# Decoder layer on one core: tile stage in finer steps, three sums for batch 0, TensorE sums for the last two tiles, and a reordered front and end of batch 0

## The chip, the cores and the metric

One core of a Trainium2 chip runs the kernel. The time is device microseconds of one launch; the median of the runs counts. A profile of one launch shows what each engine did: PE (TensorE matmul; PEld is its weight load), DVE (VectorE), ACT (ScalarE), POOL (GpSimd), SP (SyncE, which here only starts DMAs). "q" behind an engine's name is its DMA-issuing side.

## The reference, cut to what matters

The inputs are `x` (2 batches x 512 tokens x 128), a text context (2 x 77 x 128) and weights, all float32.

```
h   = layernorm(x);  q, k, v = h Wq, h Wk, h Wv
a   = softmax(q) D**-0.5 @ (softmax(k, over tokens)^T v)
x1  = x + layernorm(h + a Wo + bo) gamma + beta          # linear attention
h1  = layernorm(x1)
rho = sum_d w_d tanh(ctx Ws + h1 W + b)                   # 512 x 77 scores
x2  = x1 + tanh(..Wcw) h1 + tanh(..Wcb), from softmax(rho) ctx
h2  = layernorm(x2);  top 2 of 8 experts by h2 gate_w + gate_b
y_e = silu(((h2 w1+b1) * (h2 w2+b2)) wg + bg) w3 + b3     # 128->256->256->128
out = x2 + sum over the two experts of prob * y_e
```

## The kernel before, in words

Each engine has one hand-written instruction list; semaphores join them, so a wait holds everything behind it on its engine. A stage number or name such as `attention(b, "AT")` or `cross_end(b, 9)` is a step that appears in the lists of several engines.

1. Front: batch 0's attention, on all engines, with extra transposes on PE (`keep_clock`, L635 with `ident`). After batch 0's `FT` is there, the scores begin.
2. Scores, 40 groups (20 per batch, four text rows each, 128x512 a row): DVE adds three rows (`add_row`, L995), ACT adds and squashes the fourth (L544) and applies tanh to the other three (L548), PE multiplies by `w` (`score_group`, L699). A ring of 8 groups lies between them. In batch 0's 20 groups, batch 1's attention is put between rows (`attention_dve`, `attention_pe`). In batch 1's 20 groups, batch 0's end is (`end_dve`, `end_pe`, `end_act`): softmax over the scores, x2, norm, gate, ranks, slots. `N0` is the first group of batch 1. The last step writes `slot` (L1100).
3. Dispatch: POOL scatters the rows of batch b (with token number and probability) to DRAM `sent[b]` in expert order with 8 indirect DMAs (`scatter`, L443); SP loads them back as `hs` (L348) in tiles of 128 rows, 15 tiles a batch: 8 home tiles, one per expert, and 7 overflow tiles whose weights SP copies to `over_w` (L363, `ring<-wall`).
4. Tile stage, 30 tiles. For tile n PE does `tile_up(n+1)` (L784), the transpose `tile_hT(n+2)` (L635), `tile_down(n-1)` (L805), `tile_gate(n)` (L794); DVE does `tile_z` (L1143) and the copy `tile_hT` (L1152); ACT does `silu_part` (L592), `up_part` (L583), `y_part` (L602). Batch 1's end is put between them by tile number: `chain_pe` ahead of `tile_down`, `chain_z` between `tile_z` and `tile_hT` on DVE, `chain_hT` behind it, `chain_silu` and `chain_y` on ACT.
5. Combine: POOL adds tile i of batch b with an indirect accumulating DMA to one of two DRAM sums, `total[b][i % 2]` (`combine`, L455). One sum starts with x2 and biases (`start_rows`, L353), the other with zeros. A combine waits for the one before on the same sum to land. At the end of a batch SP copies the odd sum to `out` (L367) and POOL adds the even one to it by an accumulating DMA (`add_even`, L465).

POOL's list in the tile stage, in order: `scatter(0)`, then `combine(0, i)` for 15 tiles with `rstd_of` ahead of i = 3, `copy_rows(1)` ahead of 4 and `scatter(1)` ahead of 6, `add_even(0)`, 15 combines of batch 1, `add_even(1)`.

```
                turn, side = divmod(i, 2)
                ...
                if positive(turn):
                    pool.wait_ge(combined[b][side], 16 * turn)
```

Of the kernel before, what the change touches and what calls it, by code (L numbers as in the profile page):

```python
# [42 lines left out]
BY_ACT = 1  # L43


def decoder_layer_program(nc, x, ctx, q_mask, Wq, Wk, Wv, Wo, bo, gamma, beta, Ws, W, w, xb, Wcw, bcw,
# [14 lines left out]
    for kind in [(k, b) for b in range(B) for k in ("in", "attn", "x")] + [("ffn", b) for b in range(B)]:  # L61
        LN[kind] = len(LN)
# [13 lines left out]
    with ExitStack() as stack:  # L76
# [73 lines left out]
        rstd = sb("rstd", [P, C])  # L150

# [55 lines left out]

        hT = sb("hT", [P, 2, P])
# [3 lines left out]

        sent = [nc.dram_tensor(f"sent{b}", [NT * P, ROW], F32, kind="Internal").ap() for b in range(B)]
        total = [[nc.dram_tensor(f"total{b}_{i}", [L + P, D], F32, kind="Internal").ap() for i in range(2)]
                 for b in range(B)]

# [9 lines left out]
        combined = [[sem(f"combined{b}_{i}") for i in range(2)] for b in range(B)]  # L226
        over_w_in = [[sem(f"over_w_in{b}_{k}") for k in range(OVER)] for b in range(B)]
        odd_copied = [sem(f"odd_copied{b}") for b in range(B)]
# [3 lines left out]
        route_ready, pad_ready, second_rows = (  # L232
            sem(n) for n in ("route_ready", "pad_ready", "second_rows"))
# [4 lines left out]
            "centred", "rhoT", "exp_in", "wsbs_pre", "x2", "h2", "h2T", "dtop", "probs", "used", "slot", "owner",  # L238
            "over_cols", "z", "hT", "we", "weT", "start")}
# [6 lines left out]
            "rho", "h2T", "gate", "rank", "hT", "up", "g", "y", "over_cols", "weT", "b3")}  # L246
# [41 lines left out]
        hT_bank, y_bank, g_bank = bank[4], bank[5], bank[6]  # L288
        SPLIT = 3
# [11 lines left out]
        def _(sp):  # L301
# [12 lines left out]
            sp.dma_start(ctx_sb[:], ctx.rearrange("b t d -> t b d")).then_inc(ctx_in, 16)  # L314
            for i, m in enumerate((bo, gamma, beta)):
# [4 lines left out]
            for b in range(1, B):  # L320
                load_x(b)

# [14 lines left out]
            for b in range(B):  # L337
# [4 lines left out]
                sp.dma_start(total[b][1].rearrange("(c p) d -> p c d", p=P),  # L342
                             zeros.broadcast_to([P, C + 1, D])).then_inc(pads_stored, 16)

            for b in range(B):
                sp.wait_ge(scattered[b], 16 * TOPK * C)
                for i, tiles in enumerate((slice(0, SPLIT), slice(SPLIT, NT))):
# [3 lines left out]

                sp.wait_ge(v["start"], b + 1)
                sp.dma_start(total[b][0][0:L].rearrange("(c p) d -> p c d", p=P), start_rows[:, b])\  # L353
                    .then_inc(start_stored[b], 16)
                sp.wait_ge(v["owner"], 2 * (b + 1))
                if b == 0:
                    sp.wait_ge(t["rho"], B * GROUPS)
                    sp.wait_ge(weights_in, 16 * 4 * E)
                for k in range(OVER):
                    e = sp.value_load(owner[0:1, b, k:k + 1], min_val=0, max_val=E - 1)  # L360
                    if b > 0:
                        sp.wait_ge(t["y"], (b - 1) * NT + E + k + 1)
                    sp.dma_start(over_w[:, k, :], wall[:, bass.ds(e * WCOL, WCOL)]).then_inc(over_w_in[b][k], 16)  # L363
            even, odd = 16 * ((NT + 1) // 2), 16 * (NT // 2)
            for b in range(B):
                sp.wait_ge(combined[b][1], odd)
                sp.dma_start(out[b], total[b][1][0:L]).then_inc(odd_copied[b], 16)  # L367
# [4 lines left out]
        def _(pool):  # L372
# [9 lines left out]
            def rstd_of():  # L382

                nonlocal ln
                pool.wait_ge(var_ready, ln + 1)
                nc.gpsimd.tensor_tensor(rstd[:], var_eps[:], minus_half[:], ALU.pow)\  # L386
                    .then_inc(rstd_ready, 1)
                ln += 1

            def attention_rows(b):  # L390

                pool.wait_ge(ln_rows_in, 16 * 3)
                pool.wait_ge(v["h0"], b + 1)
                nc.gpsimd.tensor_tensor(h0bo[:], h0[:, b],
                                        ln_rows[:, 0:1, :].broadcast_to([P, C, D]), ALU.add)\
                    .then_inc(pool_rows, 1)
                nc.gpsimd.tensor_tensor(xbeta[:], x_sb[:, b * C:(b + 1) * C, :],
# [36 lines left out]
            def scatter(b):  # L434

                pool.wait_ge(pads_stored, 16 * 3 * B)
# [10 lines left out]
            def combine(b, i):  # L447

                turn, side = divmod(i, 2)
# [10 lines left out]
            def add_even(b):  # L460


# [789 lines left out]
```

## Time and profile before

| | us |
|---|---|
| median of 3 runs | 240.24 |
| lowest and highest | 238.63, 246.47 |
| the profiled execution, its own time | 239.78 |
| its span in the trace | 238.0 |

The trace's times run from the start of the span; 1.78 us of the profiled execution's own time lie outside it.

### The profile page before, as it was taken

Reading aid. Unit: us, or ns where it says so; the run is one execution under the profiler, and the core shown is the slowest. Engines: PE = TensorE matmul, PEld = TensorE weight load, DVE = VectorE, ACT = ScalarE, POOL = GpSimd, SP = SyncE. Lnnn points to the kernel's source line nnn. Section 1 sums busy time; section 2 is a strip of 40 time slices with the busy share of each in tenths; the row PEclk is TensorE's granted clock in tenths of the full one; section 3 lists DMA queues with packets and bytes.
Section 4 is the critical chain, followed back from the end, with each engine's and each line's share of the span. In section 5 each row is a group of like instructions: output and inputs, shape, how many; then the busy total and the mean of one; then the engine's idle time right before and its main releaser. Section 6 shows DMA issues by size and latency. Waiting matters only on the chain.

```text
span 238.0 us, 3836 instructions
## 1 busy us (share of the span) xinstructions
PE 176.4 (74%) x1268; PEld 121.9 (51%) x1268; DVE 136.1 (57%) x492; ACT 140.0 (59%) x266; POOL 89.0 (37%) x90
## 2 busy tenths in 40 slices
PE   7859898848966784977969578699999999950000
PEld 7549675302100210514317468689999999940000
DVE  2648899899899799696706556834342424200000
ACT  2230047988999979799935844834666665630000
POOL 3441370021000001208710273477622736587730
PEclk9999999985879687587599999999999999995555
DMA  4799808900000000001157981121899435233332
GB/s 121 157 257 303 272 2 207 256 9 1 0 3 0 0 0 0 3 1 34 34 142 274 374 253 14 12 46 60 203 389 388 86 66 66 26 33 33 33 66 44
DMA packets 27168, 25.38 MB, mean 107 GB/s; under 512 B 2143, under 2 KB 24797, under 8 KB 27117
## 3 DMA queue, kind: packets, MB, share of 16 engines
q1 hardware_dynamic: 21277, 21.24, 28.8%
q0 software_dynamic: 5296, 3.65, 12.1%
q10 hardware_dynamic: 576, 0.26, 0.4%
q8 instruction: 10, 0.16, 0.3%
q14 instruction: 9, 0.07, 0.1%
HBM read 9.62 MB, written 7.39 MB: 71 GB/s over the span
## 4 chain that ended last, share of the span: by engine, by line
PE 38%; DVE 25%; ACT 12%; POOL 11%; issue 7%; DMA 5%; POOLq 0%; DVEq 0%
PE bank L784 9%; PE bank L794 9%; ACT ring L548 6%; DVE ring L995 6%; PE bank L699 5%; PE bank L805 5%; POOL total L455 5%; POOL sent L443 4%; PE bank L635 4%; ACT ring L544 3%; DVE stats L901 2%; POOL rstd L386 2%; DMA total<-shared 1%; DMA shared<-in_x_dram 1%; DMA shared<-sent 1%
## 5 line engine op out<-in xcount | busy, mean ns | idle before, releaser
L455 POOL DMA_INDIRECT total<-shared x30 | 46.6, 1554 | 46.1 <-ACT shared L602 24.4
L699 PE MATMUL bank<-ring,w_pad 128*32 128x512 f32 x308 | 52.9, 776 | 14.0 <-ACT ring L548 13.9
L548 ACT ACTIVATE ring<-ring 128x1536 f32<-128x1536 f32 x38 | 56.0, 1473 | 4.6 <-DVE ring L995 4.5
L995 DVE TENSOR_SCALAR ring<-FT,txtT 128x512 f32<-128x512 f32 x114 | 50.1, 500 | 0.5 <-PE bank L699 0.4
L386 POOL TENSOR_TENSOR rstd<-var_eps,minus_half 128x4 f32<-128x4 f32 x8 | 9.5, 1189 | 69.6 <-DVE var_eps L906 69.6
L699 PEld LDWEIGHTS bank<-ring,w_pad 128*32 128x32 f32 x308 | 8.6, 126 | 45.1 <-ACT ring L548 33.6
L544 ACT ACTIVATE ring<-FT,txtT 128x512 f32<-128x512 f32 x40 | 28.2, 710 | 0.0
L1152 DVE COPY hT<-bank 128x128 f32<-128x128 f32 x30 | 8.6, 288 | 33.0 <-PE bank L635 33.0
L443 POOL DMA_INDIRECT sent<-hrow,slot x16 | 18.4, 1152 | 14.7 <-DVE slot L1100 10.1
L602 ACT ACTIVATE shared<-bank,shared 128x128 f32<-128x128 f32 x30 | 11.0, 368 | 15.5 <-PE bank L805 15.5
L784 PE MATMUL bank<-hT,wall 128*128 128x128 f32 x128 | 17.2, 277 | 3.1 <-DVE hT L1152 3.1
L635 PE MATMUL bank<-ident 128*128 128x128 f32 x136 | 18.3, 301 | 1.5 <-POOL ident L378 1.5
L635 PEld LDWEIGHTS bank<-ident 128*128 128x128 f32 x136 | 17.7, 158 | 2.1 <-POOL ident L378 1.5
L794 PE MATMUL bank<-shared,wall 128*128 128x128 f32 x128 | 17.1, 277 | 2.0 <-DVE shared L1143 2.0
L784 PEld LDWEIGHTS bank<-hT,wall 128*128 128x128 f32 x128 | 15.6, 192 | 4.3 <-DVE hT L1152 4.3
L794 PEld LDWEIGHTS bank<-shared,wall 128*128 128x128 f32 x128 | 15.6, 192 | 2.4 <-DVE shared L1143 2.4
L592 ACT ACTIVATE s<-bank,cols 128x128 f32<-128x128 f32 x32 | 10.0, 364 | 9.1 <-PE bank L794 9.0
L784 PE MATMUL bank<-hT,ring 128*128 128x128 f32 x112 | 14.9, 276 | 0.0
L794 PE MATMUL bank<-shared,ring 128*128 128x128 f32 x112 | 14.8, 275 | 0.0
L635 PE MATMUL bank<-ident,shared 128*128 128x128 f32 x54 | 12.1, 278 | 3.6 <-DMA shared<-sent 1.7
L583 ACT ACTIVATE x2b<-bank,cols 128x128 f32<-128x128 f32 x32 | 10.0, 370 | 7.2 <-PE bank L784 7.2
L784 PEld LDWEIGHTS bank<-hT,ring 128*128 128x128 f32 x112 | 13.6, 192 | 0.1
(183 smaller groups left out, 251.5 us busy)
## 6 DMA issues: line engine op xcount, KB each, us to landing
ring<-wall SPq DMA_DIRECT2D x14, 640.0 KB, 5.6
wall<-in_L_ffn_w_dram SPq DMA_DIRECT2D x24, 128.0 KB, 4.7
wall<-in_L_ffn_wg_dram SPq DMA_DIRECT2D x8, 256.0 KB, 4.3
sent<-pad_row SPq DMA_DIRECT2D x2, 975.0 KB, 7.4
shared<-sent SPq DMA_DIRECT2D x2, 780.0 KB, 5.7
total<-pad_row SPq DMA_DIRECT2D x2, 320.0 KB, 5.6
shared<-in_x_dram SPq DMA_DIRECT2D x2, 256.0 KB, 3.9
total<-start_rows SPq DMA_DIRECT2D x2, 256.0 KB, 5.9
```

Source lines behind the costliest of these rows:

```text
L386: nc.gpsimd.tensor_tensor(rstd[:], var_eps[:], minus_half[:], ALU.pow)\
L443: nc.gpsimd.indirect_dma_start(out=sent[b], out_offset=bass.IndirectOffsetOnAxis(ap=slot[:, b, k, c:c + 1], axis=0), in_=hrow[:, b, k, c, ...
L455: nc.gpsimd.indirect_dma_start(out=total[b][side], out_offset=bass.IndirectOffsetOnAxis(ap=hs[:, b, i, TOK:TOK + 1].bitcast(U32), axis=0), ...
L544: last = nc.scalar.activation(ring[:, slot, i, :], FT[:, b, :], ACT.Tanh, bias=txtT[:, b * T + t0 + i:b * T + t0 + i + 1])
L548: last = nc.scalar.activation(ring[:, slot, 0:n - BY_ACT, :], ring[:, slot, 0:n - BY_ACT, :], ACT.Tanh)
L602: nc.scalar.activation(ys[:, i, :], y_bank[:, 0:D], ACT.Copy, scale=hs[:, b, i, PROB:PROB + 1]).then_inc(a["y"], 1)
L635: return nc.tensor.transpose(out_ap, in_ap, ident[0:k, 0:k])
L699: mm = nc.tensor.matmul(bank[7][q * QW:(q + 1) * QW, :], w_pad[:, QW - 1 - row:2 * QW - 1 - row], ring[:, slot, i, :], start=(row == 0), s ...
L784: mm = nc.tensor.matmul(acc[:, c * P:(c + 1) * P], weights(n, which * FF + c * P, P), hT[:, n % 2, :], start=True, stop=True)
L794: mm = nc.tensor.matmul(g_bank[:, c * P:(c + 1) * P], weights(n, GATE + k * FF + c * P, P), z[:, n % 2, k, :], start=(k == 0), stop=(k == ...
L805: mm = nc.tensor.matmul(y_bank[:, 0:D], s[:, n % 2, k, :], weights(n, DOWN + k * D, D), start=(k == 0), stop=(k == FC - 1))
L995: ins = nc.vector.tensor_scalar(ring[:, slot, i, :], FT[:, b, :], txtT[:, b * T + t0 + i:b * T + t0 + i + 1], None, ALU.add)
```

## The change

- Front. Batch 1's input is loaded five DMAs earlier on SP; its norm's statistics are made right behind batch 0's first norm, in buffers of their own (`moments_in1`, `var_in1`, `rstd_in1`), and applied after batch 0's step `C`; POOL's rows for it (`attention_rows(1)`) move ahead of two `rstd_of`, into the unused `start_rows`. PE takes blocks of h0 and h1 one by one as DVE finishes them. PE does `WvWo` and `AT` ahead of `qE`. The mask is scaled later.
- Batch 0's end. Its steps come one to three groups earlier, `norm_stats` and the slots are steps of their own, ACT's tanh of step 3 goes between L544 and L548, and from group N0 + 10 on DVE adds all four rows, so that ACT does one tanh of 128x2048 a group.
- Tile stage. Batch 1's end is in smaller steps at three places of a tile on PE and two on DVE; `hT`'s copy comes ahead of the steps `"max"` and 2. POOL's `rstd_of`, `copy_rows(1)` and `scatter(1)` come before combines 1, 3 and 5. SP loads batch 1's slots after its first weight copy. SP's waits are one per copy.
- Sums. Batch 0 has three DRAM sums, batch 1 two. The last two tiles of batch 1 aren't combined by POOL: PE multiplies their rows by a 0/probability matrix `match` (built by DVE from token numbers) into PSUM. The sums are loaded to SBUF, added by DVE and stored to `out` by SP; `add_even` and the copy of the odd sum are gone.

The diff, cut to its core:

```diff
+SUMS = (3, 2)
+LAST = 2
...
+        def rows_by_act(g):
+
+            return 0 if g >= GROUPS + 10 else BY_ACT
...
-        end_pe = {N0 + 6: [6], N0 + 7: [7], N0 + 9: [9], N0 + 11: [10], N0 + 12: [11, 12]}
-        end_act = {N0 + 3: [1], N0 + 5: [3], N0 + 10: [7]}
-        end_dve = {(N0 + 7, 0): [0], (N0 + 7, 2): ["max"], (N0 + 9, 2): [2], (N0 + 10, 2): [4], (N0 + 12, 0): [5],
-                   (N0 + 13, 0): [6], (N0 + 14, 0): [7], (N0 + 14, 2): ["used", 8], (N0 + 15, 0): [9, "we", "owner"],
-                   (N0 + 15, 2): [10], (N0 + 16, 2): [11], (N0 + 18, 1): [12]}
+        end_pe = {N0 + 5: [6, 7], N0 + 7: [9], N0 + 11: [10], N0 + 12: [11, 12]}
+        end_act = [{N0 + 3: [1], N0 + 9: [7]}, {N0 + 4: [3]}]
+        end_dve = {(N0 + 7, 0): [0], (N0 + 7, 2): ["max"], (N0 + 8, 1): [2, "sums"], (N0 + 9, 0): [4, "stats"],
+                   (N0 + 10, 1): [5], (N0 + 11, 0): [6], (N0 + 12, 0): [7, "used"], (N0 + 12, 2): [9, 8, "slots"],
+                   (N0 + 13, 0): ["we", "owner"], (N0 + 14, 0): [10], (N0 + 15, 2): [11], (N0 + 17, 1): [12]}
...
-        chain_pe = {4: [6], 5: [7], 6: [9], 8: [10], 9: [11], 10: [12]}
-        chain_z = {0: ["max"], 1: [2], 4: [6], 5: [7], 8: [10], 9: [11], 10: [12]}
-        chain_hT = {2: [4], 3: [5], 5: ["used"], 6: [8, 9, "we", "owner"]}
-        chain_silu, chain_y = {1: [1]}, {2: [3], 5: [7]}
-        RSTD_AT, ROWS_AT, SCATTER_AT = 3, 4, 6
+        chain_pe = [{0: [0], 5: [6], 6: [9], 8: [10]}, {5: [7], 8: [11]}, {8: [12]}]
+        chain_act = [{1: [1], 6: [7]}, {}, {2: [3]}]
+        chain_dve = [{2: ["sums"], 3: [4], 5: [5], 6: [7, "used"], 8: [10, 11], 9: [12]},
+                     {0: ["max"], 1: [2], 3: ["stats"], 5: [6], 6: [8, 9, "slots"], 7: ["we", "owner"]}]
+        RSTD_AT, ROWS_AT, SCATTER_AT = 1, 3, 5
+        LOAD_AT = 8
+        TOKENS_AT, FIRST_SUM_AT, MATCH_AT = 20, 25, 26
...
+            def load_sums(b):
+                sp.wait_ge(start_stored[b], 16)
+                for i in range(SUMS[b]):
+                    sp.wait_ge(combined[b][i], 16 * len(range(i, SUMMED[b], SUMS[b])))
+                    rows_of = start_rows[:, b] if i == 0 else hrow[:, b, i - 1, :, 0:D]
+                    sp.dma_start(rows_of, total[b][i][0:L].rearrange("(c p) d -> p c d", p=P)).then_inc(sums_in[b], 16)
...
+            for k in range(OVER):
+                copy_weights(0, k)
+            for i in range(E, NT):
+                copy_weights(1, i - E)
+                if i == LOAD_AT:
+                    load_slots(1)
+            store_start(1)
             for b in range(B):
...
+                load_sums(b)
+                store_rows(b)
...
-                turn, side = divmod(i, 2)
+                turn, side = divmod(i, SUMS[b])
...
+            pool.wait_ge(t["rho"], B * GROUPS)
+            nc.gpsimd.iota(token_i, pattern=[[1, L]], base=0, channel_multiplier=0).then_inc(tokens_ready, 1)
+            for i in range(SUMMED[0]):
...
+            for i in range(SUMMED[1]):
                 combine(1, i)
-            add_even(1)
...
             attention(0, "kE")
-            attention(0, "qE")
             pe.wait_ge(v["cols"], 1)
...
+            attention(0, "AT")
+            attention(0, "qE")
             pe.wait_ge(v["WvWo"], 1)
-            attention(0, "AT")
             attention(0, "C")
...
+            def tile_sum(n):
+
+                b, i = divmod(n, NT)
+                j = i - SUMMED[b]
+                pe.wait_ge(v["match"], 1)
+                pe.wait_ge(a["y"], n + 1)
+                for c in range(C):
+                    mm = nc.tensor.matmul(sum_bank[j][:, c * P:(c + 1) * P], match[:, j, c * P:(c + 1) * P], ys[:, i, :],
+                                          start=True, stop=True)
+                mm.then_inc(t["sum"], 1)
...
+            def add_sums(b):
+
+                dve.wait_ge(sums_in[b], 16 * SUMS[b])
+                for i in range(1, SUMS[b]):
+                    ins = nc.vector.tensor_tensor(start_rows[:, b], start_rows[:, b], hrow[:, b, i - 1, :, 0:D], ALU.add)
+                    if i + 1 < SUMS[b] or b + 1 == B:
+                        link(ins)
+                return ins
...
+                if n == TOKENS_AT:
+                    dve.wait_ge(tokens_ready, 1)
+                    link(nc.vector.tensor_copy(token_f, token_i))
+                if n == FIRST_SUM_AT:
+                    add_sums(0).then_inc(v["rows"], 1)
+                if n == MATCH_AT:
+                    match_last()
+            add_sums(1)
```

## Rows read from the trace of the kernel before

**Rows 1.** Windows: PE, PEld, DVE, ACT, POOL busy (count), PE clock, DMA share, GB/s.

```profile
90.00:100.00 10.00, 7.56 (x36) 2.98 (x36) 8.29 (x29) 9.41 (x10) 2.76 (x2) 0.62 0.01 2
...
125.00:165.00 40.00, 32.36 (x275) 29.82 (x275) 23.47 (x101) 23.46 (x62) 18.72 (x16) 1.00 0.48 152
165.00:213.00 48.00, 46.57 (x410) 45.82 (x408) 16.68 (x60) 29.26 (x96) 26.05 (x18) 1.00 0.61 156
```

**Rows 2.** Timeline of the tail: start, us, engine, line, work, idle before.

```profile
208.42 0.37 ACT L602 ACTIVATE shared<-bank,shared 128x128 f32<-128x128 f32 x1 [0.28 <-PE bank L805]
...
213.06 0.37 ACT L602 ACTIVATE shared<-bank,shared 128x128 f32<-128x128 f32 x1 [0.80 <-PE bank L805]
...
227.04 1.54 POOL L455 DMA_INDIRECT total<-shared  x1 [0.42 <-issue]
228.33 0.52 SPq L367 DMA_DIRECT2D out_dram<-total  x1
231.73 0.91 POOL L465 DMA_DIRECT2D out_dram<-total  x1 [3.16 <-DMA out_dram<-total]
```

**Rows 3.** Timeline of POOL, tile stage.

```profile
155.33 1.00 POOL L443 DMA_INDIRECT sent<-hrow,slot  x1 [0.30 <-issue]
...
165.57 1.59 POOL L455 DMA_INDIRECT total<-shared  x1 [0.30 <-issue]
...
195.92 0.96 POOL L465 DMA_DIRECT2D out_dram<-total  x1 [3.11 <-DMA out_dram<-total]
```

**Rows 4.** Line L455 in all; last, DMA issues of 172 to 182 us and median landing.

```profile
  DMA total<-shared: 12.5, 5
...
DMA to landing us min/median/max: 3.2/3.3/8.5
...
total<-shared POOLq DMA_INDIRECT x3, 7.8
```

**Rows 5.** Timeline of PE, tile stage.

```profile
124.10 0.30 PE L635 MATMUL bank<-ident,shared 128*128 128x128 f32 x1 [1.69 <-DMA shared<-sent]
...
125.04 1.07 PE L699 MATMUL bank<-ring,w_pad 128*32 128x512 f32 x8
...
135.25 1.16 PE L784 MATMUL bank<-hT,wall 128*128 128x128 f32 x8 [2.82 <-DVE hT L1152]
...
141.04 1.16 PE L794 MATMUL bank<-shared,wall 128*128 128x128 f32 x8 [1.73 <-DVE shared L1143]
...
152.09 0.71 PE L805 MATMUL bank<-wall,s 128*128 128x128 f32 x4 [1.84 <-ACT s L592]
```

**Rows 6.** Timeline of all engines, tile stage.

```profile
130.70 1.28 ACT L555 ACT_TABLE_LOAD   x1
...
153.24 0.17 DVE L1100 CAST slot<-slot_f 128x8 uint32<-128x8 f32 x1
```

**Rows 7.** Timeline of all engines, front.

```profile
18.67 1.12 DVE L958 SCALAR_TENSOR_TENSOR shared<-bank,rq,shared 128x128 f32<-128x128 f32 x4 [1.31 <-PE bank L676]
...
31.03 4.39 DVE L995 TENSOR_SCALAR ring<-FT,txtT 128x512 f32<-128x512 f32 x4
31.26 1.39 POOL L394 TENSOR_TENSOR shared<-shared,ln_rows 128x512 f32<-128x512 f32 x1 [1.30 <-DVE shared L913]
```

**Rows 8.** Timelines of PE, DVE and ACT, batch 0's end.

```profile
93.50 1.93 PE L699 MATMUL bank<-ring,w_pad 128*32 128x512 f32 x8 [0.92 <-ACT ring L548]
...
106.05 0.17 DVE L1100 CAST slot<-slot_f 128x8 uint32<-128x8 f32 x1
...
115.56 2.06 DVE L995 TENSOR_SCALAR ring<-FT,txtT 128x512 f32<-128x512 f32 x5
...
119.64 1.47 ACT L548 ACTIVATE ring<-ring 128x1536 f32<-128x1536 f32 x1
```

**Rows 9.** Groups by form, DVE and ACT: busy us, mean ns.

```profile
L1004 DVE COPY rhoT<-bank 128x512 f32<-128x512 f32 x2 | 1.4, 692 | 1.9 <-PE bank L699 1.9
...
L544 ACT ACTIVATE ring<-FT,txtT 128x512 f32<-128x512 f32 x40 | 28.2, 710 | 0.0
```

More of the change, by code:

```diff
@@ L237, in decoder_layer_program @@
             "cols", "WvT", "WvWo", "txt", "h0", "neg_kmax", "neg_qmax", "kE", "AT", "C", "h1", "added",
-            "centred", "rhoT", "exp_in", "wsbs_pre", "x2", "h2", "h2T", "dtop", "probs", "used", "slot", "owner",
-            "over_cols", "z", "hT", "we", "weT", "start")}
+            "centred", "mask", "rhoT", "exp_in", "wsbs_pre", "x2", "h2", "h2T", "dtop", "probs", "used", "slot", "owner",
+            "over_cols", "z", "hT", "we", "weT", "start", "match", "rows", "att", "first")}
         copied = {n: sem("copied_" + n) for n in ("h0T", "qET", "h1T", "FT")}
@@ L471, in _ @@
             rstd_of()
+            rstd_of(var_in1, rstd_in1)
             attention_rows(0)
@@ L497, in _ @@
                 combine(0, i)
-            add_even(0)
-            for i in range(NT):
+            for i in range(SUMMED[1]):
                 combine(1, i)
-            add_even(1)
         @block.scalar
@@ L542, in tanh_group @@
                     act.wait_ge(t["rho"], g - RING + 1)
-                for i in range(n - BY_ACT, n):
+                for i in range(n - by_act, n):
                     last = nc.scalar.activation(ring[:, slot, i, :], FT[:, b, :], ACT.Tanh,
                                                 bias=txtT[:, b * T + t0 + i:b * T + t0 + i + 1])
-                if n > BY_ACT:
+                for stage in end:
+                    cross_end(0, stage)
+                if n > by_act:
                     act.wait_ge(v["added"], adds_done(g))
-                    last = nc.scalar.activation(ring[:, slot, 0:n - BY_ACT, :], ring[:, slot, 0:n - BY_ACT, :],
+                    last = nc.scalar.activation(ring[:, slot, 0:n - by_act, :], ring[:, slot, 0:n - by_act, :],
                                                 ACT.Tanh)
@@ L621, in _ @@
                     silu_part(n - 1)
-                for stage in chain_silu.get(n, []):
+                for stage in chain_act[0].get(n, []):
                     cross_end(1, stage)
@@ L627, in _ @@
                     y_part(n - 1)
-                for stage in chain_y.get(n, []):
+                for stage in chain_act[2].get(n, []):
                     cross_end(1, stage)
@@ L914, in norm_apply @@
                                                    rstd[:, c:c + 1], ALU.subtract, ALU.mult)
+                    if block_done is not None:
+                        last.then_inc(block_done, 1)
                 return last
@@ L1022, in cross_end @@
                             .broadcast_to([P, C, TP]), ALU.mult)
-                    link(last)
+                    last.then_inc(v["att"], 1)
+                if stage == "sums":
+                    dve.wait_ge(v["att"], b + 1)
                     link(nc.vector.tensor_reduce(sums[:].rearrange("p k c -> p (k c)"),
@@ L1037, in cross_end @@
                     last.then_inc(v["x2"], 1)
+                if stage == "stats":
                     dve.wait_ge(v["x2"], b + 1)
@@ L1209, in _ @@
             for g in range(GROUPS + 1, B * GROUPS):
-                for i in range(GROUP - BY_ACT):
+                for i in range(GROUP - rows_by_act(g)):
                     for stage in end_dve.get((g, i), []):
@@ L1218, in _ @@
                 tile_z(n)
-                for stage in chain_z.get(n, []):
+                for stage in chain_dve[0].get(n, []):
                     cross_end(1, stage)
@@ L1222, in _ @@
                     tile_hT(n + 2)
-                for stage in chain_hT.get(n, []):
+                for stage in chain_dve[1].get(n, []):
                     cross_end(1, stage)
+                if n == TOKENS_AT:
[6 more added lines that the diff above has]
+            add_sums(1)
+            for j in range(LAST):
+                dve.wait_ge(t["sum"], j + 1)
+                more = sum_bank[j][:, :].rearrange("p (c d) -> p c d", c=C)
+                ins = nc.vector.tensor_tensor(start_rows[:, 1], start_rows[:, 1], more, ALU.add)
+                if j + 1 < LAST:
+                    link(ins)
+            ins.then_inc(v["rows"], 1)
 _INS = ["x", "ctx_1024", "mask_BxS2_ik0", "L0_attn_Wq", "L0_attn_Wk", "L0_attn_Wv", "L0_attn_Wo",
```

181 lines of the change are left out of this document (111 added, 70 removed).

## The prediction

> **What bounds the kernel now.** I read the chain of waits first, then windows, then the timelines of the stretches in which the chain changes engine.
>
> The tail. The last tile's `y_part` is done at 213.4, the span ends at 238.0, and PE has nothing to do in between [rows 2]. In it POOL starts a combine every 2.0 us: the last `y_part` starts come 2.32 apart (208.42 and 213.06 for two tiles), yet the last combine starts at 227.04. POOL is seven tiles behind. After it the odd sum's copy (228.33) and the accumulating store (231.73 to the end, 6.3) follow [rows 2]. So 24.6 of 238 us are POOL's backlog and the closing copies.
>
> Where the backlog arises. `scatter(1)` takes from 155.33 to 165.57, 10.2 us; `add_even(0)` holds POOL for 4.1 [rows 3]. A combine costs POOL 1.54, with its gap 1.84; five times, 12.5 us in all, it stood waiting for an earlier combine to land, which normally takes 3.3 and took 7.8 while the 640 KB weight copies ran [rows 4].
>
> The tile stage itself is PE's from 165 on (46.57 busy of 48) but not before (32.36 of 40) [rows 1]. The gaps are four large ones: 1.69 for the first slots, then 2.82, 1.73 and 1.84 where batch 1's chain holds DVE or ACT [rows 5]. The first two come about since DVE waits for ACT's exp ahead of `hT`'s copy, and ACT reloads a table for 1.28 [rows 6].
>
> Ahead of it the order is ACT's: groups of 0.61 + 1.37 us (durations of 0.71 and 1.47 overlap) [rows 8, 9]. PE's first tile transpose is at 124.10, 17.9 us after `slot`, and the last tanh ends at 121.1 [rows 5, 8]. In the front, four DVE adds last 4.39 us while POOL makes batch 1's rows [rows 7]; undisturbed five take 2.06 [rows 8].
>
> **Front.** Moving batch 1's norm and POOL's rows away clears that stretch: four adds cost 1.7 instead of 4.4, 2.7 less. The reordered PE steps (AT ahead of qE) spare about 0.8 on the way to L958, which PE now ends 1.31 late [rows 7], and the block-wise handover about 0.4 more. Against this: DVE waits for batch 1's input and makes its statistics (1.5) ahead of `neg_kmax`. Its cost lies between 0 and 1.5; the DMA moves five places forward, so I take 0.5. PE's `keep_clock(36)` is not shortened, so PE can't follow DVE's full gain. I take 2.0 for the front, between 0.5 and 3.5.
> A rule bears on this: the Trainium skill, GPSIMD Engine Reference, section Specifications, says that GpSimd shares SBUF interfaces with VectorE and contends with DVE instructions that use both ports or read two SBUF tensors. By it the moved POOL rows would slow other DVE steps instead, L965 and L973, up to the same 2.7; the row at 31.03 agrees that an add suffers. By the page alone the front would give about nothing and the end be 219.
>
> **Batch 0's end.** `slot` comes about three groups earlier in DVE's list, at 1.98 a group nearly 6; but PE's gate matmuls and the score groups stay in order, so I count 2.5 beside the front's 2.0: slot at 101.7. With the unchanged 17.9 the first slots are there at 119.6 instead of 124.1. ACT saves one 128x512 pass (0.61) and pays for 512 more elements in the other (1.37 less 0.61 over 1024 elements, 0.38): 0.23 a group, 2.3 in ten groups. DVE gains ten adds of 0.41, 4.1 us [rows 8], just where it also has the chain. Nearest bounds: ACT-bound, the last tanh ends at 121.1 - 2.0 - 2.3, 116.8; DVE-bound, all 4.1 minus the front's 2.0 lands on the end, 123. I take 119, and the tile stage starts 5.0 earlier (range 2 to 8).
>
> **Tile stage.** `hT`'s copy is no longer behind the wait for exp, so `tile_up(3)` doesn't wait: the 2.82 shrink to the 1.1 of up and transpose gained, since `tile_down(1)` still waits for ACT's table reload. The 1.73 goes, because `norm_stats` comes behind the tile's copy, and its follow-on waits with it. The step with the slots is still one piece on DVE (an estimate: some 20 small operations of about 0.2, like the one at 153.24 [rows 6], 3.8 us with the tile's own) against PE's 2.8 of queued work, so about half of the 1.84 stays. With small gaps: 4.5 (range 1 to 6). `slot` of batch 1 then comes 5.0 + 3.7 earlier, at 144.7.
> The two `tile_sum` (4 matmuls each) and the copies at the end lie in parallel with the last combine; the int-to-float copy, two `match` operations of 0.5 and two adds of 0.7 at tiles 20 to 26 fall on a DVE that is busy 16.68 of 48 [rows 1]; they cost nothing unless a tile's slack of 1.4 is exceeded, up to 1.
> Last `y_part` but two then: 208.42 - 9.5 + 0.37, 199.3.
>
> **POOL.** `rstd_of` now stands ahead of combine 1 and waits until 134; behind it are combines 1 to 4, free before 144.7. `scatter(1)`: 144.7 to 155. Then ten combines of batch 0 and thirteen of batch 1. Three sums let three be in flight: 7.8/3 is 2.6 at worst, 1.84 at best. At 1.97 each, 22 starts later is 198.5, so POOL just catches up with tile 27's y at 199.3. Three other waits were weighed. SP's start store stands behind the last weight copy, about 167, and lands by 174 at most, when batch 1's first combine is due. Batch 1's slots are asked for at 157 and needed by PE at 162. `add_sums(0)` stands in DVE's list at tile 25, near 190; the sums are in SBUF by 182. Behind it are `tile_z` and `tile_hT`, so PE would wait for it too.
>
> **The end.** Combine 27 starts at 199.5, lands 3.3 later [rows 4], the sums are loaded in 3.4 plus 0.5 for the second DMA (228.33 to 231.73 is such a copy), three DVE steps of 0.7 (128x512 from PSUM: 692 ns [rows 9]; one reads SBUF alone), the store and the end as now 6.3 [rows 2]: 199.5 + 3.3 + 3.9 + 2.1 + 6.3 = 215.1. The store from SBUF to `out` isn't in the old trace: the nearest landings are 3.4 (that copy) and 7.8 (under load) [rows 2, 4], so the end lies between 213 and 217 in the span; the old end of 6.3 is between them and holds the program's own end too. With the 1.78 outside the span, 216.9: 217 beside the profiled execution's 239.78, which is 0.5 below the median of 240.24. 217 stands for the median too.
>
> **Rivals.**
> 1. Combines still wait for landing. The weight copies fall on the same 20 us in which POOL catches up. If landing stays 7.8, eight combines take 2.6: 0.63 x 8, 5 us later: 222. For it: 12.5 us of such waits now. Against: the copies are issued one per tile. The Trainium skill, DMA: Bandwidth & Descriptors, section Issuing engines are not separate DMA queues, says that all issuers' DMAs interleave on the same 16 DMA engines; the 7.8 beside 3.3 agrees.
> 2. DVE bounds batch 0's end, and the tile stage starts hardly earlier: 221 to 222. For it: DVE 8.29 busy of 10 there [rows 1], 4.1 more to do. Against: a ring of eight groups.
> 3. The finer steps don't do what they say: ACT's table reloads and PE's in-order waits keep batch 1's chain as long. Then only the earlier start remains: 217 + 4.5, 221.5. Two of these three together: 226.
> 4. Slower than before: PE falls to its lower clock in the tile stage. A score group took 1.07 at a granted clock of 1.00 and 1.93 in a stretch of 0.62 [rows 1, 5, 8]; a tile of 2.32 would cost some 1.9 more. From 12 of the 30 tiles on, the 23 us are gone; with all, 217 + 57 = 274. Against: the clock was 1.00 in both windows of the stage, across gaps of 2.8 [rows 1, 5], and the change makes the gaps smaller.
>
> **How the numbers follow.** Forecast, 213 to 220: 0.50. Rival 1: 0.17, rival 2 or 3 alone: 0.17, two together: 0.08, rival 4: 0.03; better than the forecast, near 211: 0.05. The range leaves out rival 4 and the far ends: 211 to 227. A difference of 2% is about what can be told here. Faster by more holds in all cases but rival 4: 0.96; within 2%: 0.02; slower: 0.02.
>
> **What would show it.** Front: adds at FT of 0.4 us, FT about 1 us earlier. Batch 0: `slot` near 102, first transpose of tiles near 119. Tile stage: no wait over 2 us on PE, batch 1's slot near 145. POOL: its last combine within 2 us of the third last y. End: 15 to 16 us from that combine's start. I'd be wrong if POOL's last combine came over 4 us late, or if PE's first tile were later than 122.

## The result, and the profile after

| | before | after |
|---|---|---|
| median, us | 240.29 (4 runs) | 228.36 (4 runs: 227.12 to 233.15) |
| profiled execution, its own time | 239.78 | 227.12 |
| its span | 238.0 | 225.4 |

The ratio is 0.952, with a 95% interval of 0.944 to 0.961: faster, by 12 us and not by the 23 forecast. 228.4 also lies 1.4 above the range. The ratios leave out runs that took over 1.5% longer than the fastest of the same kernel; the medians and ranges have all of them.

In the changed kernel the scatter is L490, the combine L502, DVE's row adds L1068, `slot` L1179, the score group L744, the tile transposes L680, `y_part` L645 (the last two tiles L648), `add_sums` L1219, the adds of PE's own sums L1339, the loads of the sums L395, the store to `out` L399.

First the front and batch 0's end, all engines; they answer to [rows 7] and [rows 8].

```profile
28.23 0.69 ACT L573 ACTIVATE FT<-bank,cols 128x512 f32<-128x512 f32 x1 [1.22 <-PE bank L731]
...
29.03 1.67 DVE L1068 TENSOR_SCALAR ring<-FT,txtT 128x512 f32<-128x512 f32 x4 [3.02 <-ACT FT L573]
...
97.63 0.17 DVE L1179 CAST slot<-slot_f 128x8 uint32<-128x8 f32 x1
```

The four adds take 1.67 us, as expected, and `slot` is there at 97.63: 8.4 us earlier than before, where 4.5 were forecast (2.5 beside the front's 2.0). Up to here the change does better than predicted. Now POOL's timeline behind it (start, us, engine, line, work, idle before), then DVE's over the same time:

```profile
98.69 1.11 POOL L490 DMA_INDIRECT sent<-hrow,slot  x1 [8.01 <-DVE slot L1179]
100.10 2.43 POOL L490 DMA_INDIRECT sent<-hrow,slot  x1 [0.30 <-issue]
...
104.36 8.84 POOL L490 DMA_INDIRECT sent<-hrow,slot  x1 [0.30 <-issue]
113.51 0.96 POOL L490 DMA_INDIRECT sent<-hrow,slot  x1 [0.30 <-issue]
```

```profile
104.85 2.84 DVE L1068 TENSOR_SCALAR ring<-FT,txtT 128x512 f32<-128x512 f32 x7
107.62 1.11 DVE L1196 SCALAR_TENSOR_TENSOR start_rows<-bank,wsbs,x 128x128 f32<-128x128 f32 x4
108.66 4.42 DVE L1068 TENSOR_SCALAR ring<-FT,txtT 128x512 f32<-128x512 f32 x11
```

One of the eight scatters holds POOL for 8.84 us, where the next four take 0.96 each. It ends at 113.20; DVE's eleven adds in a row end at 113.08. The eight take 19.6 us together (98.69 to 118.26), before they took 12.8. The window of the long one (PE, PEld, DVE, ACT, POOL, clock, DMA share, GB/s):

```profile
104.96:113.08 8.12, 7.49 (x48) 2.41 (x48) 8.12 (x22) 7.38 (x5) 8.12 (x1) 0.79 0.00 0
```

DVE is busy all of it and the DMA engines none: no memory traffic is under way that POOL could wait for. PE then waits 7.56 us for the first slots, and its first tile transpose is at 122.41, against 124.10 before [rows 5]. PE's timeline of the tile stage has three waits left that answer to the four large ones there:

```profile
122.41 0.45 PE L680 MATMUL bank<-ident,shared 128*128 128x128 f32 x1 [7.56 <-DMA shared<-sent]
...
135.13 0.71 PE L850 MATMUL bank<-wall,s 128*128 128x128 f32 x4 [1.85 <-ACT s L634]
...
150.64 0.71 PE L850 MATMUL bank<-wall,s 128*128 128x128 f32 x4 [1.07 <-ACT s L634]
```

So PE's own work got shorter: 86.4 us from the first transpose to the last y (208.85), with 0.9 us of sums in it, where 89.0 passed before. But the last combine starts at 213.34. POOL's timeline of the tile stage, answering to [rows 3]:

```profile
151.58 1.00 POOL L490 DMA_INDIRECT sent<-hrow,slot  x1 [3.07 <-DVE slot L1179]
...
161.84 1.60 POOL L502 DMA_INDIRECT total<-shared  x1 [0.30 <-issue]
163.74 1.58 POOL L502 DMA_INDIRECT total<-shared  x1 [0.30 <-issue]
...
172.46 1.54 POOL L502 DMA_INDIRECT total<-shared  x1 [3.42 <-ACT shared L645]
...
178.07 1.54 POOL L502 DMA_INDIRECT total<-shared  x1 [1.97 <-DMA total<-shared]
182.08 1.55 POOL L502 DMA_INDIRECT total<-shared  x1 [2.47 <-DMA total<-shared]
...
192.32 1.54 POOL L502 DMA_INDIRECT total<-shared  x1 [1.26 <-DMA total<-shared]
...
203.48 1.55 POOL L502 DMA_INDIRECT total<-shared  x1 [1.56 <-DMA total<-shared]
...
213.34 1.54 POOL L502 DMA_INDIRECT total<-shared  x1 [0.30 <-issue]
```

22 steps from 161.84 to 213.34 make 2.34 us each, not 1.97. The long ones are waits for an earlier combine on the same sum, three back in batch 0 and two back in batch 1 (from 187.65 on). The wait at 172.46 is put down to ACT's tile, but that tile was long done (POOL is behind); the combine issued at 163.74 landed 8.0 us later, just before 172. DMA issues of 161 to 173 us, as in [rows 4]:

```profile
ring<-wall SPq DMA_DIRECT2D x5, 640.0 KB, 8.5
...
total<-shared POOLq DMA_INDIRECT x5, 8.2
```

The end, all engines, answering to [rows 2]:

```profile
216.64 0.36 SPq L395 DMA_DIRECT2D start_rows<-total  x1
217.04 0.51 SPq L395 DMA_DIRECT2D hrow<-total  x1
220.53 0.69 DVE L1219 TENSOR_TENSOR start_rows<-start_rows,hrow 128x512 f32<-128x512 f32 x1 [15.91 <-DMA hrow<-total]
221.26 1.41 DVE L1339 TENSOR_TENSOR start_rows<-start_rows,bank 128x512 f32<-128x512 f32 x2
222.69 0.38 SPq L399 DMA_DIRECT2D out_dram<-start_rows  x1
```

From the last combine's start to the end of the span it is 12.1 us; before it was 11.0 [rows 2], forecast were 15.6.

So two questions stand: what held POOL at 104.36, and what keeps POOL's combines nine us behind `y_part`.

### The profile page after: what moved, and what is told of

It is laid out like the page before. It is cut to its first block, busy times and chain, and to the rows that moved or that the text cites. A ratio compares the mean times of both kernels' runs of the same rounds, so it can differ in the third digit from the quotient of the medians.

```text
span 225.4 us, 3892 instructions
## 1 busy us (share of the span) xinstructions
PE 168.3 (75%) x1284; PEld 119.7 (53%) x1284; DVE 142.3 (63%) x511; ACT 137.9 (61%) x256; POOL 91.6 (41%) x87
## 3 DMA queue, kind: packets, MB, share of 16 engines
q0 software_dynamic: 4720, 2.99, 10.3%
## 4 chain that ended last, share of the span: by engine, by line
PE 39%; DVE 22%; ACT 17%; POOL 9%; DMA 7%; issue 4%; POOLq 0%; SPq 0%; ACTq 0%; DVEq 0%
PE bank L839 11%; PE bank L829 11%; ACT ring L590 8%; POOL sent L490 7%; PE bank L850 6%; DVE ring L1068 6%; PE bank L680 5%; ACT ring L584 3%; DVE stats L965 3%; ACT L634 2%; PE bank L744 2%; DMA hrow<-total 2%; DMA shared<-in_x_dram 1%; DMA total<-shared 1%; ACT s L634 1%
## 5 line engine op out<-in xcount | busy, mean ns | idle before, releaser
L590 ACT ACTIVATE ring<-ring 128x1536 f32<-128x1536 f32 (+1 forms) x38 | 59.9, 1591 | 3.3 <-DVE ring L1068 3.1
L744 PE MATMUL bank<-ring,w_pad 128*32 128x512 f32 x308 | 46.7, 678 | 17.7 <-ACT ring L590 17.5
L502 POOL DMA_INDIRECT total<-shared x28 | 44.0, 1570 | 26.0 <-ACT shared L645 12.3
L1068 DVE TENSOR_SCALAR ring<-FT,txtT 128x512 f32<-128x512 f32 x124 | 51.6, 481 | 3.9 <-ACT FT L573 3.0
L433 POOL TENSOR_TENSOR rstd<-var_eps,minus_half 128x4 f32<-128x4 f32 x7 | 7.9, 1131 | 67.6 <-DVE var_eps L970 67.6
L744 PEld LDWEIGHTS bank<-ring,w_pad 128*32 128x32 f32 x308 | 7.5, 114 | 46.6 <-ACT ring L590 42.4
L490 POOL DMA_INDIRECT sent<-hrow,slot x16 | 25.3, 1579 | 15.3 <-DVE slot L1179 11.1
L584 ACT ACTIVATE ring<-FT,txtT 128x512 f32<-128x512 f32 x30 | 21.3, 716 | 0.0
L680 PE MATMUL bank<-ident,shared 128*128 128x128 f32 x54 | 12.7, 285 | 9.3 <-DMA shared<-sent 7.6
L680 PE MATMUL bank<-ident 128*128 128x128 f32 x136 | 17.0, 288 | 1.5 <-POOL ident L425 1.5
L680 PEld LDWEIGHTS bank<-ident 128*128 128x128 f32 x136 | 16.4, 150 | 2.0 <-POOL ident L425 1.5
L645 ACT ACTIVATE shared<-bank,shared 128x128 f32<-128x128 f32 x28 | 10.3, 368 | 10.0 <-PE bank L850 10.0
L839 PEld LDWEIGHTS bank<-shared,wall 128*128 128x128 f32 x128 | 15.6, 192 | 0.2 <-DVE shared L1241 0.2
L829 PEld LDWEIGHTS bank<-hT,ring 128*128 128x128 f32 x112 | 13.6, 192 | 0.1
```

The source lines that it names most:

```text
L490: nc.gpsimd.indirect_dma_start(out=sent[b], out_offset=bass.IndirectOffsetOnAxis(ap=slot[:, b, k, c:c + 1], axis=0), in_=hrow[:, b, k, c, ...
L502: nc.gpsimd.indirect_dma_start(out=total[b][side], out_offset=bass.IndirectOffsetOnAxis(ap=hs[:, b, i, TOK:TOK + 1].bitcast(U32), axis=0), ...
L584: last = nc.scalar.activation(ring[:, slot, i, :], FT[:, b, :], ACT.Tanh, bias=txtT[:, b * T + t0 + i:b * T + t0 + i + 1])
L590: last = nc.scalar.activation(ring[:, slot, 0:n - by_act, :], ring[:, slot, 0:n - by_act, :], ACT.Tanh)
L645: nc.scalar.activation(ys[:, i, :], y_bank[:, 0:D], ACT.Copy, scale=hs[:, b, i, PROB:PROB + 1]).then_inc(a["y"], 1)
L680: return nc.tensor.transpose(out_ap, in_ap, ident[0:k, 0:k])
```

## The experiments

Each kernel was run four or five times; those of one chip are compared with each other. On that of the first four the kernel before took 238.8 (232.81 to 241.6), on that of the next four 242.88 (238.32 to 243.6), on that of the last three 238.7 (233.98 to 244.04). The first four are a_gap, a_three, a_twosums and a_oldsteps, the next b_last6, b_pace, b_nocopy and c_best, the last a_oldend, d_gap3 and d_s33. Kernels that are the same up to batch 0's `slot` had it between 97.6 and 99.3, so starts are told apart from 2 us on, and the changed kernel itself ran on yet another chip. Each kernel has one trace, of one execution; every time within a kernel is read from it.

### What holds the scatter

**a_gap**: DVE waits on a semaphore between adds, so that they don't run back to back.

```diff
                 if i == n - rows_by_act(g) - 1:
                     ins.then_inc(v["added"], 1)
+                    if g >= GROUPS + 12:
+                        dve.wait_ge(v["added"], adds_done(g))
+                elif g >= GROUPS + 12:
+                    link(ins)
```

> The changed kernel with one edit: from group N0 + 12 on DVE waits for each of its adds to end before it starts the next (four waits a group). Theory A, that DVE's unbroken run of adds keeps POOL from SBUF: the fourth scatter DMA of batch 0, 8.84 us in the changed kernel, falls under 3 us, the eight together take 12 to 14 us instead of 19.6, PE's first tile transpose comes at 116 to 118 instead of 122.4, and the whole is 4 to 6 us faster, near 222. Theory B, that the DMA side (queue or memory) held that one DMA: POOL's 8.84 stays within 1 us, and the kernel is the same or up to 1 us slower for the longer adds.

Measured: 223.06 (220.08 to 224.07). POOL's scatters in its timeline:

```profile
101.63 1.43 POOL L490 DMA_INDIRECT sent<-hrow,slot  x1 [0.30 <-issue]
103.36 0.96 POOL L490 DMA_INDIRECT sent<-hrow,slot  x1 [0.30 <-issue]
...
109.85 0.96 POOL L490 DMA_INDIRECT sent<-hrow,slot  x1 [0.30 <-issue]
```

and the window of the same place, where DVE is nearly as busy as in the changed kernel (8.74 of 9.20, against 9.08 there):

```profile
104.00:113.20 9.20, 7.06 (x40) 2.26 (x36) 8.74 (x20) 7.19 (x4) 5.29 (x6) 0.69 0.13 43
```

No scatter takes over 1.43 us, all eight 10.6. It is thus not how busy DVE is but that its adds come without a gap: theory A, and not B. The price shows on DVE: eleven adds take 5.71 us instead of 4.42, and with all four rows on DVE the last tanh ends at 120.87, 5.3 later than in the changed kernel. PE's first tile transpose is at 119.83, later than the 116 to 118 expected, and there it is held by its own score groups, not by slots. The span is 4.1 us shorter (221.3), and beside a_oldsteps, which ran like the changed kernel and on a_gap's chip, it is 4 to 5 us faster.

**a_three**: ACT keeps its row to the end, DVE adds three.

```diff
-            return 0 if g >= GROUPS + 10 else BY_ACT
+            return BY_ACT
```

> The changed kernel with ACT adding one row of each group again in all groups (three on DVE). Theory A: DVE runs out of adds earlier in each group and waits for ring slots, so POOL gets gaps; the eight scatters take 12 to 15 us as before the change, the last tanh ends some 2 us later (117.5 instead of 115.5), PE's first transpose is at 117 to 119, and the time is 2 to 4 us lower than the changed kernel's. Theory B: the scatters stay near 19.6 us, and the time is the same within 1 us, since 7 us of PE's wait hide ACT's 2 us.

Measured: 222.84 (218.95 to 225.25), as fast as a_gap. The longest scatter is 2.58, the eight take 13.6 us. Behind `slot` DVE has a quarter fewer adds a group, and before its steps from PSUM it waits for PE for 0.51, 0.22 and 0.18 us, where the changed kernel shows no wait; it never waits for the ring there, as I had expected. First tile transpose 117.87 after a wait of 1.78, last tanh done at 116.2, 0.6 later than in the changed kernel. Handing ACT's row to DVE, the part that I had costed at a gain of 2.3 us on ACT, freed ACT and took more from POOL.

**a_oldend**: as a_three, and batch 0's end back at the groups of the kernel before.

```diff
-        end_pe = {N0 + 5: [6, 7], N0 + 7: [9], N0 + 11: [10], N0 + 12: [11, 12]}
+        end_pe = {N0 + 6: [6], N0 + 7: [7], N0 + 9: [9], N0 + 11: [10], N0 + 12: [11, 12]}
...
-                   (N0 + 10, 1): [5], (N0 + 11, 0): [6], (N0 + 12, 0): [7, "used"], (N0 + 12, 2): [9, 8, "slots"],
+                   (N0 + 12, 0): [5], (N0 + 13, 0): [6], (N0 + 14, 0): [7], (N0 + 14, 2): ["used", 8],
```

> The changed kernel with batch 0's end at its old groups and three rows on DVE in all groups: against the run with three rows and the new places it shows what the earlier places alone are worth. If slot's place sets the start of the tile stage, slot comes 5 to 6 us later than with the new places (104 instead of 99), the first transpose at 121 to 122 instead of 117.9, and the end 3 to 4 us later. Rival, that the last tanh (117.5) and the scores behind it would have held the tile stage anyway: under 2 us later.

Measured: 220.36 (219.57 to 223.45); the profiled execution is the one of 223.45, so only the front is read from it. `slot` at 100.08 against 99.18 in a_three, which is within the spread of equal kernels, and first transpose 117.85 against 117.87. The 5 to 6 us expected did not show. So the earlier places give `slot` at most 1 or 2 us and the tile stage nothing; of the 8.4 us some 6 come from elsewhere (100.08 against 106.05 before, at the same groups). 3.5 of these 6 are there at `rhoT`'s copy, ahead of all these steps; the rest no run here explains.

### What POOL's combines wait for

**a_twosums**: two sums for batch 0 as well.

```diff
-SUMS = (3, 2)
+SUMS = (2, 2)
```

> The changed kernel with two DRAM sums for batch 0 instead of three. If the third sum is worth what I gave it, landing of 8 us divided by two is 4.0 a combine instead of 2.7, so the first five or six combines beside the weight copies lose 1.3 us each: POOL's last combine comes 5 to 8 us later, and so does the end. Rival: what limits is the DMA engines' total work in that stretch, and with fewer in flight each lands sooner: the end moves by under 2 us.

Measured: 230.58 (229.24 to 232.48), 2.1 above the median of a_oldsteps; span 229.0 against 225.4; last combine 217.24, 3.9 later than with three sums. The third sum is worth 2 to 4 us, less than the 5 to 8 expected and more than the rival's. Here two scatters were held, for 3.23 and 5.09 us, and first transpose was at 121.83. a_oldsteps and b_pace, the same kernel up to there, show the same pair (3.23 with 5.08 or 5.09).

**a_oldsteps**: batch 1's chain in the old places.

```diff
-        chain_pe = [{0: [0], 5: [6], 6: [9], 8: [10]}, {5: [7], 8: [11]}, {8: [12]}]
+        chain_pe = [{0: [0], 4: [6], 5: [7], 6: [9], 8: [10], 9: [11], 10: [12]}, {}, {}]
...
-        RSTD_AT, ROWS_AT, SCATTER_AT = 1, 3, 5
+        RSTD_AT, ROWS_AT, SCATTER_AT = 3, 4, 6
```

> The changed kernel with batch 1's chain steps back at their old tile numbers and old order against hT's copy, and POOL's three insertions back at combines 3, 4 and 6. From the two traces the finer steps shortened the stretch from PE's first tile transpose to the last y by 2.5 us (88.96 to 86.44, with 0.9 of sum matmuls more): PE's last y then 3 us later than 208.85. If POOL sets the end, only slot's place counts: slot of batch 1 stands 28.9 us behind the first transpose in both, so the end moves under 2 us. If the finer steps matter as forecast (4.5 us), the end is over 4 us later.

Measured: 228.5 (226.64 to 230.53), no other than the changed kernel. PE's waits are back:

```profile
134.83 1.16 PE L829 MATMUL bank<-hT,wall 128*128 128x128 f32 x8 [1.74 <-DVE hT L1250]
140.62 1.16 PE L839 MATMUL bank<-shared,wall 128*128 128x128 f32 x8 [1.73 <-DVE shared L1241]
151.66 0.71 PE L850 MATMUL bank<-wall,s 128*128 128x128 f32 x4 [1.84 <-ACT s L634]
```

The last y comes 3.7 us later (212.56), `slot` of batch 1 2.2 later (152.82), and the last combine starts at 213.17, as in the changed kernel (213.34). POOL's `scatter(1)` began 3.3 us later (154.90), but one more combine stood ahead of it, so that 22 and not 23 came behind. The finer steps do what they say, on an engine that doesn't set the end.

**b_last6**: PE takes the last six tiles of batch 1 instead of two, all into one PSUM bank, and DVE builds one match a tile.

```diff
-LAST = 2
+LAST = 6
...
-                for c in range(C):
-                    mm = nc.tensor.matmul(sum_bank[j][:, c * P:(c + 1) * P], ..., start=True, stop=True)
+                if j == 0:
+                    nc.tensor.matmul(sum_bank[:, :], ident[:], pad_row[:, 0:1].broadcast_to([P, L]),
+                                     start=True, stop=False)
+                for c in range(C):
+                    mm = nc.tensor.matmul(sum_bank[:, c * P:(c + 1) * P], ..., start=False, stop=last)
```

> The changed kernel with the last six tiles of batch 1 summed on TensorE instead of the last two, all into one PSUM bank (a first 512-column matmul of zeros opens it), one match a tile on DVE from tile 21 on, one add at the end. Theory P, that POOL's backlog sets the end: four combines fewer at 1.95 each put POOL's last combine at 205.5 instead of 213.3, and the end 7 to 8 us earlier (218), while PE's last y comes some 3 us later (212). Rival, that PE and the closing steps behind it set the end as soon as POOL is relieved a little: less than 4 us.

Measured: 220.64 (218.94 to 221.04), 0.923 of before [0.915, 0.931]. POOL's last combine is at 203.59, 9.8 earlier, as theory P had it (four combines at 2.34 are 9.4); the last y at 211.17, and the end hangs on PE's last sum. Its first tile transpose was at 120.63, 1.8 earlier than in the changed kernel, although the two are the same up to there (the longest hold was 4.77 us here, not 8.84). PE is busy 38.00 of the 38 us from 165 to 203.

**b_pace**: batch 1's weight copies two tiles apart, its start rows stored behind the load of the slots.

```diff
-                    sp.wait_ge(t["y"], (b - 1) * NT + E + k + 1)
+                    sp.wait_ge(t["y"], (b - 1) * NT + E + 2 * k + 1)
...
                     load_slots(1)
-            store_start(1)
+                    store_start(1)
```

> The changed kernel with SP's weight copies of batch 1 started every second tile instead of every tile, and batch 1's start rows stored right behind its slot loads. Theory W, that the copies in a row keep combines from landing: spread over 28 us instead of 18 they halve the DMA share, combines land in 4 to 6 us instead of 8, of the 10 us that POOL waits there some 5 go, and the end is 3 to 5 us earlier. Rival, that the same bytes cost the same wait wherever they are: no change within 1 us.

Measured: 227.1 (225.2 to 228.61), last combine 213.79. The longest landing fell from 9.9 to 7.2 us, and nothing came of it (the rival's case): the copies ended later, and the combines went on at 2.38 us each.

**b_nocopy**: batch 1's weight copies left out; its seven overflow tiles use batch 0's weights, so part of the result is missing.

```diff
             for i in range(E, NT):
-                copy_weights(1, i - E)
                 if i == LOAD_AT:
                     load_slots(1)
...
-                    pe.wait_ge(over_w_in[b][i - E], 16)
+                    pe.wait_ge(over_w_in[0][i - E], 16)
```

> The changed kernel without batch 1's weight copies: its seven overflow tiles take batch 0's weights, so that part of the result is left out. Theory W: all combines land in 3.3 to 4 us, POOL runs at 1.85 to 2.0 a combine and its last one starts at 205 to 207, near the y that it waits for (204.6); the end is 6 to 8 us earlier and is the floor for any spacing of the copies. Rival, that the slot loads and combines themselves make the waits: less than 3 us.

Measured: 224.58 (224.21 to 225.3). The 23 combines run from 162.59 to 210.55, 2.18 each, where the changed kernel has 2.34; by that the copies cost 3.5 us of the difference to the forecast's 1.97 (8.2 us). The last combine was expected at 205 to 207. The 3.5 are uncertain by 2: a_gap, a_three and a_oldend, with all copies and the same list of combines, have 2.36, 2.25 and 2.37. Without the copies it is still 0.33 a combine above the unhindered 1.85. Waits of 1.7, 1.7 and 3.0 for landings are left in POOL's timeline at 171.5, 187.7 and 204.7, near the load of batch 1's slots, and the loads and the store of the sums; that these are the cause is not shown. The held scatter is there again, 8.84 us, from 105.07 to 113.91.

### Together

**c_best**: a_three, b_last6 and b_pace.

> The changed kernel with three rows on DVE and one on ACT in all groups, the last six tiles on TensorE and batch 1's weight copies every second tile. If the causes are POOL held by DVE, POOL's backlog and landing under the copies, the gains add up to where PE is the bound: first transpose at 118, last y 90 us later at 208, end 9 us behind it: a span of 212 to 215, a time of 214 to 217. If one of them was only another's shadow, 218 or more.

Measured: 216.38 (215.96 to 219.43), 0.905 of before [0.891, 0.919]. One scatter was still held, although DVE adds three rows:

```profile
104.58 6.06 POOL L490 DMA_INDIRECT sent<-hrow,slot  x1 [0.31 <-issue]
```

DVE's unbroken work, five adds, a step from PSUM and eight adds, ended at 110.52, the scatter at 110.64; here DVE had no wait for PE between them, as it had in a_three. So a_three doesn't remove the hold; that its own 2.58 us were so short because of those waits is likely, but not shown. The time lies in the 214 to 217 expected.

**d_gap3**: a_three, a_gap and b_last6. Three adds with gaps cost DVE no more than four without: 8 in 4.13 us here, so 1.55 for three, against 1.61 for four.

> The changed kernel with three rows on DVE and one on ACT, DVE waiting for each add to end from group N0 + 12 on, and the last six tiles on TensorE. Theory A: no scatter DMA over 3 us, the eight done in 11 us, slots in SBUF by 114 to 115, so that the scores alone hold the first transpose (117 to 118.5), and it comes there in every run; the span is 212 to 214. If the gaps cost ACT more than they free, the first transpose is at 120 or later and the span over 215.

Measured: 211.93 (210.88 to 213.37), the fastest of all. The kernel before had 238.7 at the median on this chip, and 233.98 at its lowest: 22 to 27 us more. `slot` is at 97.78, no scatter takes over 1.15 us, the eight end at 109.03, and PE's first tile transpose is at 115.36 without a wait. The same place in windows:

```profile
104.96:113.08 8.12, 7.04 (x36) 3.00 (x40) 7.70 (x18) 7.69 (x9) 3.16 (x4) 0.58 0.27 72
```

The span is 208.4, below the 212 to 214 expected. The last combine starts at 195.20, the last y at 203.32, and the end is PE's (lines have moved: L1226 is `add_sums`, L933 the tile's sum on PE, L1345 the add of that sum):

```profile
202.28 0.69 DVE L1226 TENSOR_TENSOR start_rows<-start_rows,hrow 128x512 f32<-128x512 f32 x1 [4.00 <-DMA hrow<-total]
203.32 0.27 ACT L648 COPY shared<-bank 128x128 f32<-128x128 f32 x1 [0.80 <-PE bank L850]
203.73 1.13 PE L933 MATMUL bank<-shared,ring 128*128 128x128 f32 x8 [0.45 <-ACT shared L648]
204.96 0.69 DVE L1345 TENSOR_TENSOR start_rows<-start_rows,bank 128x512 f32<-128x512 f32 x1 [1.99 <-PE bank L933]
205.68 0.38 SPq L399 DMA_DIRECT2D out_dram<-start_rows  x1
```

**d_s33**: d_gap3 with three sums for batch 1.

```diff
-SUMS = (3, 2)
+SUMS = (3, 3)
```

> As the kernel before it, with three sums for batch 1 too. If POOL's last combines wait for landing (1.95 a combine with two sums, 1.85 with three, and a 3 us wait beside the store of batch 0), POOL's last combine comes 1 to 3 us earlier; the end then moves under 1 us, because PE's last y and its sum matmul are already level with it.

Measured: 213.26 (210.96 to 214.3). The last combine starts 2.2 us earlier (193.00), the span is 208.4 in both: POOL no longer bounds it.

## Why the prediction was right or wrong

Against its own span of 215.1, the trace has 225.4. Read from the steps: `slot` of batch 1 at 150.6 and not 144.7 (+5.9); from it to the first of the 23 combines 11.2 and not 10.3 (+0.9); 22 steps of 2.34 and not 1.97 (+8.2); the 1.2 between 198.3 and the 199.5 that I took (-1.2); the closing 12.1 and not 15.6 (-3.5). Sum 10.3. The 5.9 are 2.8 of a late first tile transpose (122.41 and not 119.6) and 3.1 of the way from it to `slot` (28.2 and not 25.1).

- **The front**, 2.0 (0.5 to 3.5): right, at its upper end. FT is 1.8 earlier (28.23 against 30.02), the adds cost 1.67, and `rhoT`'s copy in mid-kernel comes 3.5 us earlier (76.75 against 80.22). That the moved POOL rows would slow other DVE steps by the same 2.7, the case that I had drawn from the Trainium skill, GPSIMD Engine Reference, section Specifications (219), did not come about: FT itself came earlier. Behind `rhoT`, from 78 to 98 us, the granted clock was 0.69 before, a mean over the two levels (1.2 and 2.4 GHz), and 1.00 after, the upper level. What that was worth to `slot` no run here tells for 0.69; between 0.83 (a_twosums and d_gap3, `slot` at 98.33 and 97.78) and 1.00 (97.63) it is 0.7 us at most.
```profile
78.00:98.00 20.00, 14.76 (x74) 3.62 (x74) 17.66 (x51) 18.48 (x23) 2.76 (x2) 0.69 0.00 0
```

```profile
78.00:98.00 20.00, 12.77 (x101) 3.69 (x99) 19.18 (x76) 19.76 (x23) 2.76 (x2) 1.00 0.00 1
```

- **`slot` at 101.7**: it was 97.6; the later runs put `slot` at 97.7 to 100.1. The number was too cautious, and its reason doesn't hold: I counted 2.5 us for places three groups earlier in DVE's list, and a_oldend, with the old places, has `slot` within 1 us of a_three.
- **"With the unchanged 17.9 the first slots are there at 119.6"**: this step failed first. The 17.9 are a POOL term, eight scatters and a load, and I took it as fixed while I moved it beside the densest adds and gave DVE more of them. It was 24.8 us, from the start of `slot`, where the kernel before has 18.05. In d_gap3, where nothing is held, it is 115.36 - 97.78 = 17.6. I had noted for the front that POOL's work slows DVE's adds, and didn't ask what DVE's adds do to POOL. The trace of before had the sign of it: one of its scatters took 2.71 us, from 111.75 to 114.46, beside others of 0.96 to 1.44, and five adds in a row ended at 114.33 (POOL's and DVE's timelines):
```profile
111.75 2.71 POOL L443 DMA_INDIRECT sent<-hrow,slot  x1 [0.30 <-issue]
...
112.28 2.05 DVE L995 TENSOR_SCALAR ring<-FT,txtT 128x512 f32<-128x512 f32 x5
```

The Trainium skill, GPSIMD Engine Reference, section Specifications, says that GpSimd shares its SBUF interfaces with VectorE and contends with DVE instructions in a 2-port perf mode or with two SBUF inputs. The runs show such contention with the 128x512 adds, and its size, 8.84 us for 0.96, is that of a full stop. That it is by these interfaces is argued from the page; the runs show only that unbroken adds cause it.
- **Rival 2**, DVE bounds batch 0's end: not so. The last tanh ended at 115.5, earlier than the 119 that I took. It is DVE's effect on POOL, not DVE's own length, that counted. The first transpose came only 1.7 us earlier than before, as this rival has it, but for another reason.
- **Tile stage, 4.5 (1 to 6)**: PE's part was mostly right, 3.7 us of the last y by a_oldsteps. The gain at batch 1's `slot` was over-estimated: it comes 28.2 us after the first transpose, before 29.1, forecast 25.1. Rival 3, that the finer steps do nothing: not so, by a_oldsteps they gave 3.7 us at the last y and 2.2 at `slot`.
- **"At 1.97 each"**: the largest failure, 8.2 us, and rival 1 in kind (I gave it 5 us and 0.17). The 1.97 has no source in the prediction: it lies 0.13 above the unhindered 1.84, so it leaves 2.9 us for all waits of 22 steps, where the kernel before had 12.5 in its 30 combines. I costed three in flight against the old median of 7.8. Landings reached 9.9, and in batch 1, where only two are in flight, 3.9 and 4.6 us were enough for waits of 1.26 and 1.56. The copies are 3.5 us of it by b_nocopy, with the uncertainty said there, and batch 1's missing third sum 2.2 of the last combine by d_s33; the cause of the rest stays open. My own check line said it: wrong if POOL's last combine came over 4 us late. It came 9 us behind tile 27's y (204.21), with POOL never catching up. The other sign, PE's first tile later than 122, came true as well (122.41).
- **The third sum** was worth 3.9 us at the last combine, and 3.6 in the span (229.0 against 225.4). **POOL sets the end**: right, shown by a_oldsteps (PE 3.7 longer, the end the same) and b_last6 (POOL's last combine 9.8 earlier, the span 9.2 shorter, then PE's).
- **The end**: 3.5 too long. The store of 256 KB to `out` with the program's own end took 2.7 (222.69 to 225.4); I had taken the old accumulating one's 6.3.
- **Rival 4**, PE's lower clock in the tile stage: not so, 0.97 and 1.00 in its two windows.

The two losses are one: POOL, the engine that set the end, was given its scatter in a worse place, and its combines were costed near their best pace.

## What to carry to other kernels

When a step is moved, its duration isn't moved with it: look at what the other engines do at the new place, in both directions. Cost a queue of transfers by the landing under the load that will be there, for as long as that load lasts, and not by the issue time alone. And once one engine is seen to set the end, the cheap gain is to give some of its items to an engine that ends earlier (four tiles from POOL to PE: some 6 us against b_pace on the same chip, a part of it from an earlier start of the tile stage, 120.63 against 122.39; PE was busy 38.00 of 38 us there, but its last `y_part` came 4.5 us ahead of POOL's last combine in the changed kernel), before its neighbours are made faster.

## What the runs showed of the hardware

- An indirect DMA on POOL that is issued near or in DVE's 128x512 adds from SBUF to SBUF, back to back, can be held until they end: 8.84, 8.84, 6.06 and 4.77 us, and 3.23 with 5.08 or 5.09 in each of three runs, against 0.96, with hardly any DMA traffic in that time (share 0.00 to 0.09). In the changed kernel, b_nocopy, b_last6, c_best and, with its 2.71, the kernel before, the scatter ended 0.12 or 0.13 us behind DVE's last add. In a_twosums, a_oldsteps and b_pace both scatters of the pair ended 0.83 to 0.85 behind the last of a run of adds, and so did a_three's 2.58 and a_oldend's 2.52. A semaphore wait between adds, about 0.12 us each, removes it (longest scatter 1.43 in a_gap, 1.15 in d_gap3 and d_s33).
- Not every scatter beside such adds is held: in b_last6 the one at 107.31, amid seven adds, took 1.27 us. The step from PSUM between two runs of adds (L1196 in the changed kernel) ended the hold in a_twosums, a_oldsteps and b_pace and did not in the changed kernel, b_nocopy and c_best. What decides between the two stays open.
- An accumulating combine of one tile lands in 3.2 us at the least and in 8 to 10 beside 640 KB copies. Spacing the copies out lowered the longest landing from 9.9 to 7.2 us and not the time of a combine (2.38 us against 2.34).
